# Node MLP loads at the step's end, a last chunk in three pieces, and a node block closed later, in a ten-step graph propagation

### Which function is being tuned?

```python
def step(carry, _):
    h, acc = carry
    h = jax.ops.segment_sum(w[:, None] * h[col], row, num_segments=n)
    return ((h, acc + h), None)
(_, acc), _ = jax.lax.scan(step, (x, jnp.zeros_like(x)), None, length=K_PROP)   # K_PROP = 10
...
h = jax.nn.relu(h @ W0 + b0)
return h @ W1 + b1
```

### What does the change do?

The load of side 0's next node block moves from chunk 11 to the end of the step, behind the store of over_g and the store of side 1's block; the wait for the block's store to land moves there too. The last chunk, which was handled in pieces of 8 and 6 columns, is handled in pieces of 8, 4 and 2, each with its own semaphore for landed rows, and edge rows are issued ahead of the table store in every piece. The last two columns are summed in the other PSUM buffer. The variance and scaling of side 1's node block move behind the step's crossing runs on VectorE.

```diff
-        PER = NCH + 1
-        CUT = 8
+        PIECES = ((0, 8), (8, 12), (12, CH))
+        CUTS = {t0: n for n, (t0, _) in enumerate(PIECES) if n}
+        MORE = len(PIECES) - 1
+        PER = NCH + MORE
...
+        APART = PIECES[-1][0]
+        def sums_of(c, t0, t1):
+            if c == NCH - 1 and t0 >= APART:
+                return ps[1 - c % 2][:, (t0 - APART) * D:(t1 - APART) * D]
+            return ps[c % 2][:, t0 * D:t1 * D]
...
-            def store(c, s, so_far, times):
+            def store(c, s, so_far):
                 sp.wait_ge(mlp.made, so_far)
                 sp.dma_start(node_block(xh, c, JM), both[s][0:PD, :, :, :].rearrange("p j h f -> p (j h f)")
                              ).then_inc(moved[s], 16)
-                sp.wait_ge(moved[s], times * 16)
...
-                    cut = CUT if c == NCH - 1 else 0
-                    if cut:
-                        sp.wait_ge(new_made, n * PER + (c + 1))
-                        sp.dma_start(cells[1 - q][:, c * CH:c * CH + cut, :], new[s][:, 0:cut, :]).then_inc(stored[s], 16)
...
+                    for piece, (t0, t1) in enumerate(PIECES if c == NCH - 1 else ((0, CH),)):
+                        sp.wait_ge(new_made, n * PER + (c + piece + 1))
                         for tile, p in ((tails, P - 1), (heads, 0)):
...
+                            sp.dma_start(tile[to.start + t0:to.start + t1, half, :],
+                                         new[s][p:p + 1, t0:t1, :].rearrange("p t f -> p (t f)")).then_inc(edged[s], 16)
+                        sp.dma_start(cells[1 - q][:, c * CH + t0:c * CH + t1, :], new[s][:, t0:t1, :]).then_inc(stored[s], 16)
...
                     if c == 11:
-                        store(2 * n, 0, 2 * n + 1, n + 1)
-                        if not last:
-                            load(2 * n + 2, 0)
+                        store(2 * n, 0, 2 * n + 1)
                 sp.wait_ge(over_made, n + 1)
                 sp.dma_start(cells[1 - q][0:HB, T:T + 2, :], pr.over_g[:, :, :]).then_inc(over_stored, 16)
-                store(2 * n + 1, 1, 2 * n + 2, n + 1)
+                store(2 * n + 1, 1, 2 * n + 2)
                 if not last:
-                    load(2 * n + 3, 1)
                     for side in range(2):
+                        sp.wait_ge(moved[side], (n + 1) * 16)
+                        load(2 * n + (2 + side), side)
...
-                    if c == NCH - 1:
-                        nodes(c, step)
                 dve.wait_ge(over_ready, step + 1)
...
                 dve.tensor_tensor(pr.over_total[:, :, :], pr.over_total[:, :, :], pr.over_g[:, :, :], ALU.add
                                   ).then_inc(over_added, 1)
+                nodes(NCH - 1, step)
                 dve.wait_ge(over_added, step + 1)
```

More of the change, by code:

```diff
@@ L2226, in propagate @@
         UNITS = {u: divmod(u, G) for u in range(2 * G)}
-        PER = NCH + 1
-        CUT = 8
+        PIECES = ((0, 8), (8, 12), (12, CH))
+        CUTS = {t0: n for n, (t0, _) in enumerate(PIECES) if n}
+        MORE = len(PIECES) - 1
+        PER = NCH + MORE
+        CUT = PIECES[0][1]
         FULL, SPLIT = 16 * CH, 16 * (CH - CUT)
@@ L2232, in propagate @@
                                    "over_added", "cleared", "chain"))
-        landed_last = k.sem("landed_last", st)
+        landed_last = {n: k.sem(f"landed_last{n}", st) for n in CUTS.values()}
         landed, loaded, moved, old_landed, tot_landed, tot_stored, stored, edged = (
@@ L2260, in step @@
                         for side in range(2):
-                            pool.wait_ge(stored[side], n * (NIT + side) * 16)
+                            pool.wait_ge(stored[side], n * (NIT + side * MORE) * 16)
                         pool.wait_ge(over_stored, n * 16)
@@ L2264, in step @@
                     set_limit()
+                    there = landed[s]
                     for t in range(CH):
                         at = c * CH + t
+                        if c == NCH - 1 and t in CUTS:
+                            there = landed_last[CUTS[t]]
                         pool.indirect_dma_start(gb[s][:, t, :], None, tables[q],
@@ L2269, in step @@
                                                 bounds_check=None if t else limit, oob_is_err=t > 0
-                                                ).then_inc(landed_last if c == NCH - 1 and t >= CUT else landed[s], 16)
+                                                ).then_inc(there, 16)
             step(0, 0)
@@ L2326, in step @@
                     elif not last:
-                        sp.wait_ge(stored[s], (n * (NIT + s) + (NIT - 1)) * 16)
+                        sp.wait_ge(stored[s], (n * (NIT + s * MORE) + (NIT - 1)) * 16)
                         load_old(1 - q, c + 2 - NCH)
                     if c == 11:
-                        store(2 * n, 0, 2 * n + 1, n + 1)
-                        if not last:
-                            load(2 * n + 2, 0)
+                        store(2 * n, 0, 2 * n + 1)
                 sp.wait_ge(over_made, n + 1)
                 sp.dma_start(cells[1 - q][0:HB, T:T + 2, :], pr.over_g[:, :, :]).then_inc(over_stored, 16)
-                store(2 * n + 1, 1, 2 * n + 2, n + 1)
+                store(2 * n + 1, 1, 2 * n + 2)
                 if not last:
-                    load(2 * n + 3, 1)
                     for side in range(2):
-                        sp.wait_ge(stored[side], (n + 1) * (NIT + side) * 16)
+                        sp.wait_ge(moved[side], (n + 1) * 16)
+                        load(2 * n + (2 + side), side)
+                    for side in range(2):
+                        sp.wait_ge(stored[side], (n + 1) * (NIT + side * MORE) * 16)
             sp.wait_ge(cleared, 4)
@@ L2353, in _ @@
             for s in range(2):
-                sp.wait_ge(stored[s], steps * (NIT + s) * 16)
+                sp.wait_ge(stored[s], steps * (NIT + s * MORE) * 16)
                 sp.wait_ge(tot_stored[s], steps * NIT * 16)
+                sp.wait_ge(moved[s], steps * 16)
             sp.wait_ge(over_stored, steps * 16 + 16)
@@ L2363, in turn @@
                     at = step * NCH + c
-                    cut = CUT if c == NCH - 1 else CH
                     pe.wait_ge(landed[s], landed_by(step, c))
@@ L2368, in turn @@
                     for t in range(CH):
-                        if t == cut:
+                        if c == NCH - 1 and t in CUTS:
                             last.then_inc(cols_made, 1)
-                            pe.wait_ge(landed_last, (step + 1) * SPLIT)
-                        last = pe.matmul(ps[s][:, t * D:(t + 1) * D], sums[:, c * CH + t, :], gb[s][:, t, :],
+                            t0, t1 = PIECES[CUTS[t]]
+                            pe.wait_ge(landed_last[CUTS[t]], (step + 1) * 16 * (t1 - t0))
+                            if t == APART:
+                                pe.wait_ge(summed, at)
+                        last = pe.matmul(sums_of(c, t, t + 1), sums[:, c * CH + t, :], gb[s][:, t, :],
                                          start=True, stop=True)
@@ L2382, in turn @@
                 for s in range(2):
-                    pe.wait_ge(edged[s], (step + 1) * (NIT + s) * 32)
+                    pe.wait_ge(edged[s], (step + 1) * (NIT + s * MORE) * 32)
                 pe.wait_ge(summed, step * NCH + (NCH - 1))
@@ L2399, in turn @@
                     at = step * NCH + c
[L2401 to L2404, removed]
+                    wait_for(act, stored[s], (step * (NIT + s * MORE) + c // 2) * 16)
+                    wait_for(act, edged[s], (step * (NIT + s * MORE) + c // 2) * 32)
+                    for n, (t0, t1) in enumerate(PIECES if c == NCH - 1 else ((0, CH),)):
                         act.wait_ge(stt_made, step * PER + (c + n + 1))
-                        act.activation(flat(new[s][:, t0:t1, :]), ps[s][:, t0 * D:t1 * D], ACT.Copy).then_inc(new_made, 1)
+                        act.activation(flat(new[s][:, t0:t1, :]), sums_of(c, t0, t1), ACT.Copy).then_inc(new_made, 1)
                     if c in UNITS:
@@ L2454, in turn @@
                     for t in range(CH):
-                        if t == cut:
+                        if c == NCH - 1 and t in CUTS:
                             last.then_inc(stt_made, 1)
-                            dve.wait_ge(cols_made, step * PER + (c + 2))
-                        cell = ps[s][:, t * D:(t + 1) * D]
+                            dve.wait_ge(cols_made, step * PER + (c + CUTS[t] + 1))
+                        cell = sums_of(c, t, t + 1)
                         last = dve.scalar_tensor_tensor(out=cell, in0=old[s][:, t, :],
@@ L2465, in turn @@
                     dve.wait_ge(tot_landed[s], (step * NIT + (c // 2 + 1)) * 16)
-                    dve.wait_ge(new_made, step * PER + (c + 1) + (c == NCH - 1))
-                    dve.tensor_tensor(flat(tot[s][:, :, :]), ps[s][:, 0:CH * D], flat(tot[s][:, :, :]),
-                                      ALU.add).then_inc(summed, 1)
-                    if c == NCH - 1:
```

(6 more changed lines are left out.)

### What did one profiled run look like?

The page is one execution under the profiler, slowest core; times in us unless marked ns, Lnnn a source line. Parts: engine busy times, 40 slices in busy tenths (PEclk is TensorE's granted clock), DMA queues, the critical chain, the costliest instruction groups (busy, mean ns, idle before and its releaser), DMA issues. The chain is left out here.

```text
span 8890.6 us, 63847 instructions
## 1 busy us (share of the span) xinstructions
PE 4069.9 (46%) x17494; PEld 2935.9 (33%) x17494; DVE 3780.0 (43%) x7607; ACT 1104.3 (12%) x1926; POOL 6044.0 (68%) x5708
## 2 busy tenths in 40 slices
PE   4723600221027764070156544565445665891891
PEld 2311200221012321070145444454444554560560
DVE  5733600557737666432222222222222233691691
ACT  0000000121002222202011111111101121210210
POOL 0677776775757774777667666676666746787786
PEclk7557555555556555555555555555555565995995
DMA  0000200110031001302344444444444432423524
GB/s 7 4 12 6 69 6 17 23 22 12 15 84 22 22 21 48 131 1 70 114 130 130 136 136 132 137 130 134 138 134 137 129 141 71 117 18 50 168 17 71
DMA packets 554776, 658.82 MB, mean 74 GB/s; under 512 B 356201, under 2 KB 403411, under 8 KB 550814
## 3 DMA queue, kind: packets, MB, share of 16 engines
q1 hardware_dynamic: 334658, 507.44, 17.7%
q0 software_dynamic: 219936, 149.29, 10.0%
HBM read 376.68 MB, written 322.53 MB: 79 GB/s over the span
## 5 line engine op out<-in xcount | busy, mean ns | idle before, releaser
L2267 POOL DMA_INDIRECT prop_steps_rows<-table,cols_place x1960 | 1894.2, 966 | 901.8 <-issue 616.8
L2372 PE MATMUL prop_steps_ps<-prop_steps_rows,slots_sums 128*128 128x64 f32 x3920 | 874.9, 423 | 1534.9 <-DMA prop_steps_rows<-table,cols_place 1139.7
L2372 PEld LDWEIGHTS prop_steps_ps<-prop_steps_rows,slots_sums 128*128 128x128 f32 x3920 | 847.5, 332 | 1574.2 <-issue 937.6
L2459 DVE SCALAR_TENSOR_TENSOR prop_steps_ps<-prop_steps_old,cols_keep,prop_steps_ps 128x64 f32<-128x64 f32 x1960 | 390.1, 282 | 1662.9 <-PE prop_steps_ps L2372 1662.9
L2750 POOL DMA_INDIRECT base<-conv_rows_rows_all,spline_to x392 | 635.2, 1620 | 133.5 <-issue 124.5
L193 POOL DMA_INDIRECT rec_src<-sort_rec_stage,sort_rec_idx x392 | 473.1, 1207 | 136.6 <-issue 114.7
L193 POOL DMA_INDIRECT rec_dst<-sort_rec_stage,sort_rec_idx x392 | 427.6, 1091 | 136.5 <-issue 114.7
L227 POOL DMA_INDIRECT att_rows_rows<-in_x_dram,att_rows_idx x392 | 430.1, 1097 | 132.1 <-issue 120.7
L1483 POOL DMA_INDIRECT pair_rows_rows<-x,pair_rows_idx x392 | 423.8, 1081 | 126.5 <-issue 115.2
L2816 PE MATMUL conv_rows_ps_m<-conv_rows_w,conv_rows_zt 128*128 128x320 f32 x1568 | 458.4, 436 | 3.1 <-DVE conv_rows_prod L2963 3.0
L368 PE MATMUL sort_ps_x<-sort_hot,all_identb 128*128 x1568 | 375.7, 373 | 106.9 <-DVE sort_prod L330 105.5
(11 more groups left out here) (501 smaller groups left out, 8442.5 us busy)
## 6 DMA issues: line engine op xcount, KB each, us to landing
prop_steps_old<-table SPq DMA_DIRECT2D x140, 448.0 KB, 4.7
prop_steps_tot<-total SPq DMA_DIRECT2D x140, 448.0 KB
total<-prop_steps_tot SPq DMA_DIRECT2D x140, 448.0 KB, 2.9
table<-prop_steps_new SPq DMA_DIRECT2D x130, 448.0 KB, 2.8
prop_steps_rows<-table,cols_place POOLq DMA_INDIRECT x1960, 3.6
xh<-prop_steps_both SPq DMA_DIRECT2D x20, 1250.0 KB
table<-slots_yt SPq DMA_DIRECT2D x30, 832.0 KB, 5.9
base<-conv_rows_yt SPq DMA_DIRECT2D x130, 192.0 KB, 4.3
```

Source lines behind the costliest of these rows:

```text
L2267: pool.indirect_dma_start(gb[s][:, t, :], None, tables[q], bass.IndirectOffsetOnAxis(ap=pr.place[:, at:at + 1], axis=0), bounds_check=None ...
L2372: last = pe.matmul(ps[s][:, t * D:(t + 1) * D], sums[:, c * CH + t, :], gb[s][:, t, :], start=True, stop=True)
L2459: last = dve.scalar_tensor_tensor(out=cell, in0=old[s][:, t, :], scalar=pr.keep[:, c * CH + t:c * CH + t + 1], in1=cell, op0=ALU.mult, op1 ...
```

### How fast was the old version?

| what | us |
|---|---|
| time, median of 3 runs | 8872.66 (8869.25 to 8874.75) |
| time of the profiled execution | 8892.33 |
| span of the profiled execution | 8890.6 |
| GpSimd busy in the span | 6044.0 |
| TensorE matmuls busy | 4069.9 |
| VectorE busy | 3780.0 |
| the 1,960 gathers of the ten steps, busy | 1894.2 |

### Did it help?

The kernel now needs 1.2% less time.

The changed kernel takes 8761.4 us (8755.63 to 8772.38, 4 runs) against 8873.7 us (8869.25 to 8876.92, 4 runs) before: a ratio of 0.9875, with a 95% interval of 0.9858 to 0.9892. That is 112.3 us less, 96 to 126 us by the interval.

What follows compares the result with a forecast made beforehand. The prediction took the seam between steps, filled mostly by SyncE's queue, to bound the kernel where the change acts. Nine seams at 12 us less gave 108 us, other terms adding little: 8765 us, between 8743 and 8797.

Steps and rivals of the forecast that it cites:

- The place: Seam between two steps: the kernel is bound by GpSimd's idle time there, 247.4 us over nine seams, 27.5 us each.
- 108 us: All nine seams: 9 x 12 = 108 us less, with nothing counted for the tenth step.
- SyncE's queue: In the seam: side 0's load makes the next issue take 12.67 us, with chunk 12's edge rows and stores behind it.
- the sum: Each seam: last edge row issued by about 6007.8, gather at about 6014.1 to 6015 instead of 6027.1, some 12 us less.
- Three triples of 1.9 us each: SyncE at the last chunk: three times two edge rows and a store, last edge row issued 5.2 us after 6002.6.
- The unchanged 6.3 us: End of the seam: the next step's gather still comes 6.3 us after the last edge row is issued.
- Twelve us per seam: Each of nine seams: the next gather comes some 12 us sooner with the load gone from chunk 11.
- The three pieces and the later node block add little: In the seam: pieces shorten what follows the last landing but add issues; little gain from either part, no size given.
- The reason given: In the seam: the later node block adds little because the node block was not what ended the seam.
- The doubled loads of the next step: Start of the next step: two loads together make the first chunk's stores perhaps 8 us late, with no idle gathers expected.
- The rival: Next step: doubled loads make gathers of chunks 2 and 3 wait; 15 us a step, near 8900 us; slower: 0.03.

### Why the time came out as forecast, and where a term did not

**The place.** The prediction said that the kernel is bound, where the change acts, by GpSimd's idle time between two steps (a seam). It was: 247.4 us in nine seams became 129.2, and the 119.5 us by which the ten steps got shorter are that difference and little else. The time fell by 112.3 us (ratio 0.9875, interval 0.9858 to 0.9892); 108 us had been forecast.

**The main cause** is that side 0's load of 1,250 KB no longer runs across the end of the step. With this move alone (and SyncE's wait for the stored block, which goes with it), pieces and node block left as they were, the kernel ran at 0.9881 (0.9857 to 0.9905) of the kernel before, and the seam fell from 27.5 to 16.5 us, 11.0 of the 13.1 us of the whole change. With the load and that wait put back into the changed kernel the gain was gone: ratio 1.001 (0.9991 to 1.0029), 28.3 us per seam.

**How the load cost its time** was told too narrowly. The prediction saw SyncE's queue: the issue behind the load took 12.67 us, and the last chunk's stores stood behind it. When ScalarE issued the load at the old moment, every issue of SyncE in the seam was short, but the seam was still 23.6 us and the time 0.9947 (0.9925 to 0.997) of before. A total's store, for which SyncE waits there, then took 9.6 us to land, the last edge rows 4.8 us instead of 1.5, and the last gathered rows came late as well. So of the 11.0 us that moving the load brings, the queue alone was worth 3.9; the other 7.1 stayed with the load where it was. By these lines they lie mostly in late landings; SyncE's wait for the stored block, which this kernel kept, is in them too, and put back alone into the changed kernel it cost 1.3. The kernel before shows such a landing too: behind the long issue SyncE stood idle for another 3.1 us, until the total's store had landed, a wait that the prediction left out. That the sum held in spite of this is partly luck: it charged the whole gain to the queue, and moving the load away removes the queue's part and the late landings at once.

**The sum.** The queue was expected to be free at the first piece, and it was: the first edge row is issued 0.03 us after the copy ends. Three triples of 1.9 us each were expected to put the last edge row 5.2 us after the first piece; it took 5.6. The unchanged 6.3 us from there to the gather measured 6.4. Twelve us per seam had been forecast and 13.1 were measured.

**"The three pieces and the later node block add little"** is the term that was mis-sized: beside the moved load they bring 2.1 of the 13.1 us, the step from 16.5 to 14.4 us, or 19 us over nine seams. The last edge row is issued 1.2 us sooner after the last gather, and VectorE closes the crossing runs 0.9 us sooner behind TensorE. The reason given, that the node block was not what ended the seam, was true of the kernel before, where the scaling ended 3.8 us ahead of TensorE's start. With the load's move alone VectorE was still scaling the node block when TensorE had finished, and closed the crossing runs 0.9 us late. With the load in its old place the same two parts brought nothing (28.3 us per seam), as the prediction held. What ends a wait has to be asked again for the seam as the first part of the change leaves it.

**The doubled loads of the next step** were expected to delay the first chunk's stores by some 8 us and to cost nothing. They delayed them by 5.4 us, behind issues of 10.91 and 12.22 us, and GpSimd's waits for TensorE inside the steps went from 18.2 to 17.7 us. The rival, gathers held up by the two loads, didn't come about.

**The wait for the store's landing.** SyncE's wait at chunk 11 until side 0's result had landed left that place too. It was a small part: put back alone into the changed kernel it cost 1.3 us per seam, ratio 0.9887 (0.9867 to 0.9907).

### What carries over to other kernels?

A bulk load that nothing needs soon belongs behind the last transfer that something waits for, not merely on another queue: here it made the transfers that the seam waits for land late, whichever engine issued it. Look for such a load where an issue takes many times its usual time, and test it by issuing it elsewhere at the same moment: what comes back is the queue's part, and what doesn't is for the most part the traffic's. And when one part of a change shortens a wait, work that was hidden in it can become what ends it, so a second part that is worth nothing alone may be worth 2 us beside the first.

### What did the hardware show beyond that?

Two loads of 625 KB hold the issue behind them very differently: behind 2,500 rows of 256 bytes the next issue of SyncE's queue took 7.01 us, behind 125 rows of 5 KB 0.35 us, and behind both 12.67. The 5 KB rows are not free for that: with them alone in place SyncE's queue stood for 9.3 us until a total's store had landed, and the seam was still 3.2 us longer than with the whole load moved, some of it in the wait for the stored block, which put back alone into the changed kernel cost 1.3. A long issue therefore shows only a part of what a load costs, and short issues don't show that it costs nothing.

The load does this without filling the DMA engines. In the kernel before, from 5997 to 6011 us of the span, where the load is issued and the long issue lies, the 16 DMA engines were busy for a share of 0.37 and moved 91 GB/s; in the next 6 us, with stores and loads of other shapes, the share was 0.92 and they moved 292 GB/s. By the records of single packets, 4.5 of the 5 KB rows were under way at a time on average, and never more than seven, from 5997.76 to 6005.22; then 6.0 of the 256-byte rows, to 6013.72. So the load takes its 16 us at less than a third of the rate that the same engines reach just behind it. A load in a shape that occupies more of them might cost the seam less; no run here tests that.
